# Moving the x1 sums, the first gate bank's copies and one weight-sum buffer in a convolution and gated feed-forward kernel

### Which function is being tuned?

```python
x = L0_attn_x                                   # (4, 4096, 1024)
x = layernorm(x + causal_conv(x, filt))         # filt: 2048 taps, by FFT in the reference
h = silu(x @ w1.T * w1_s) * (x @ w2.T * w2_s)   # 1024 -> 4096 (the gate)
h = gelu(h @ h1.T * h1_s)                       # 4096 -> 4096
h = gelu(h @ h2.T * h2_s)                       # 4096 -> 4096
x = layernorm(x + h @ w3.T * w3_s)              # 4096 -> 1024
```

### What does the change do?

- Pass one: `x1_sums(0, 0)` goes from behind the norm of the fourteenth convolution tile (n = 13) to the front of the last block (n = 12), `x1_sums(0, 1)` and `gate_wsum(0, 0)` to behind the statistics of tile 12. The statistics, `rstd`, norm and bf16 copy of the last tile (15) go into the first gate bank, interleaved with its copies, sums and silus.
- Pass two: the weight sums of bank 0 are kept in a cell of `R` that w3 has read, not in the second row of `ws`. The last two tiles of w3's second half use `ta` and `tbb` and not `c4` and `c3`; ScalarE's first copy waits for the norms of six of the eight tiles, and the last tile's `rstd` comes behind that copy.

```diff
-    def gwsum(p, r):
-        return 1 if p > 0 and r == 0 else r % 2
+    def gate_s(p, r, i):
+        if p > 0 and r == 0:
+            a, q = W3CELL[4]
+            return R[:, a, 4 * q + i, :]
+        return ws[:, r % 2, i * 512:(i + 1) * 512]
...
 # gate_wsum (VectorE); TensorE reads the same S[0] to S[3]
-            same = [u for u in range(r) if gwsum(p, u) == gwsum(p, r)]
-            if same:
-                v.wait_ge(s_gp, NGG * (p * NB + same[-1]) + GP3)
+            if p > 0 and r == 0:
+                v.wait_ge(s_pw3, p * 16 - 8)
+            elif r >= 2:
+                v.wait_ge(s_gp, NGG * (n - 2) + GP3)
...
 # VectorE, last convolution tiles
         for n, M in ((4, 6), (8, 8), (12, 10)):
+            if M == 10:
+                for i in range(4):
+                    v.wait_ge(s_x1T[i], 16)
+                x1_sums(0, 0)
             snapq(M)
...
             tile_stats(n)
+            if M == 10:
+                x1_sums(0, 1)
+                gate_wsum(0, 0)
             snapq(M + 1)
             norm(n)
...
             norm(n + 1)
-            if M == 10:
-                for i in range(4):
-                    v.wait_ge(s_x1T[i], 16)
-                x1_sums(0, 0)
             take(n + 2, M, 0)
...
             norm(n + 2)
-            if M == 10:
-                x1_sums(0, 1)
-                gate_wsum(0, 0)
             take(n + 3, M + 1, 0)
-            tile_stats(n + 3)
-            norm(n + 3)
+            if M < 10:
+                tile_stats(n + 3)
+                norm(n + 3)
...
 # VectorE, gate bank, behind the sum c4 + Y
                 if r > 0:
                     gate_sums(p, r - 1)
+                elif p == 0:
+                    tile_stats(NT - 1)
+                    norm(NT - 1)
                 gate(n, 1, V0, r, G11, r, c4, GV0)
...
 # VectorE, w3
-                    z = (c4, c3)[m % 2]
+                    z = (ta, tbb)[m % 2] if m % 16 >= 14 else (c4, c3)[m % 2]
...
 # ScalarE, last convolution tiles
-            rstd(n + 3)
-            x1_bf16(n + 3)
+            if M < 10:
+                rstd(n + 3)
+                x1_bf16(n + 3)
...
 # ScalarE, gate bank
                 elif p > 0:
-                    s.wait_ge(s_yn, 2 * p * NTP)
+                    s.wait_ge(s_yn, 2 * p * NTP - 4)
                 s.wait_ge(s_gp, NGG * n + GP1)
                 s.activation(c4, X, AF.Copy).then_inc(s_gt, 1)
+                if r == 0 and p > 0:
+                    rstd(NT + p * NTP - 1)
...
                 silu(c4, c4, r)
+                if n == 0:
+                    rstd(NT - 1)
                 if r > 0:
                     s.wait_ge(s_g, 4 * n)
+                elif p > 0:
+                    s.wait_ge(s_yn, 2 * p * NTP)
                 s.wait_ge(s_gp, NGG * n + GP7)
                 s.activation(ta, X, AF.Copy).then_inc(s_gt, 1)
+                if n == 0:
+                    x1_bf16(NT - 1)
...
-            for tl in range(NTP):
+            for tl in range(NTP - (p + 1 < NP)):
                 rstd(NT + p * NTP + tl)
```

More of the change, by code:

```diff
@@ L373, in tensor_program @@
                 a, b = wq[ka % NSLOT], wq[(ka + 1) % NSLOT]
-                e = ws[:, gwsum(p, r), :]
+                S = [gate_s(p, r, i) for i in range(4)]
                 X, Y, W, V0, V1, V2, V3 = (bank(7 * r + i) for i in range(7))
@@ L412, in tensor_program @@
                 t.wait_ge(s_tsum, 2 * (p + 1))
-                product(W, e[:, 0:512], tsum(0))
+                product(W, S[0], tsum(0))
                 t.wait_ge(s_gt, 3 * n + 1)
-                product(X, e[:, 512:1024], tsum(1), False)
+                product(X, S[1], tsum(1), False)
                 t.wait_ge(s_wq[(ka + 1) % NSLOT], 16 * ((ka + 1) // NSLOT + 1))
@@ L419, in tensor_program @@
                 t.wait_ge(s_gt, 3 * n + 2)
-                product(X, e[:, 1024:1536], tsum(2), False)
+                product(X, S[2], tsum(2), False)
                 room(4, s_g, 4 * n - 3)
@@ L427, in tensor_program @@
                 t.wait_ge(s_gc, 3 * n + 2)
-                product(W, e[:, 1536:2048], lambda ic: x1T(4 + ic, 1), False)
+                product(W, S[3], lambda ic: x1T(4 + ic, 1), False)
                 room(6, s_g, 4 * n - 2)
@@ L665, in gate_wsum @@
             n, k = p * NB + r, p * KPASS + 2 * r
-            h, e = wq[k % NSLOT], ws[:, gwsum(p, r), :]
-            quad = lambda u, i: u[:, i * 512:(i + 1) * 512]
+            h = wq[k % NSLOT]
+            A11, A12, A21, A22 = (h[:, i * 512:(i + 1) * 512] for i in range(4))
+            S = [gate_s(p, r, i) for i in range(4)]
             v.wait_ge(s_wq[k % NSLOT], 16 * (k // NSLOT + 1))
-            same = [u for u in range(r) if gwsum(p, u) == gwsum(p, r)]
-            if same:
-                v.wait_ge(s_gp, NGG * (p * NB + same[-1]) + GP3)
-            v.tensor_add(quad(e, 0), quad(h, 2), quad(h, 3))
-            v.tensor_sub(quad(e, 2), quad(h, 0), quad(h, 2))
+            if p > 0 and r == 0:
+                v.wait_ge(s_pw3, p * 16 - 8)
+            elif r >= 2:
+                v.wait_ge(s_gp, NGG * (n - 2) + GP3)
+            v.tensor_add(S[0], A21, A22)
+            v.tensor_sub(S[2], A11, A21)
             v.drain()
-            v.tensor_sub(quad(e, 1), quad(e, 0), quad(h, 0))
+            v.tensor_sub(S[1], S[0], A11)
             v.drain()
-            v.tensor_sub(quad(e, 3), quad(h, 1), quad(e, 1)).then_inc(s_gw, 1)
+            v.tensor_sub(S[3], A12, S[1]).then_inc(s_gw, 1)
         v.memset(eps[:], 1e-5).then_inc(s_eps, 1)
```

### What does the profiler show before the change?

How to read it: one execution, slowest core, us unless ns; L and a number is a source line. 1 busy time by engine, 2 the same in 40 slices (tenths; PEclk the granted TensorE clock), 3 DMA queues, 4 the chain that set the end, 5 groups by cost and what they waited for, 6 DMA issues and landing times.

```text
span 2468.8 us, 31424 instructions; the slowest of 8 cores (2460.5 to 2468.8 us)
## 1 busy us (share of the span) xinstructions
PE 2423.9 (98%) x11168; PEld 1094.3 (44%) x11168; DVE 1346.2 (55%) x2208; ACT 508.5 (21%) x764; POOL 209.9 (9%) x383
## 2 busy tenths in 40 slices
PE   8999899999999999999999899999999999999998
PEld 3444344444444444444444344444444444444443
DVE  7886666554544665454517666545454754545416
ACT  4432333221111111111100333211111111111100
POOL 0110000000000000000110000000000000000100
PEclk9999899999999999999999999999999999999999
DMA  6986355555555555555595355455444554445591
GB/s 183 237 234 147 74 79 85 86 86 87 90 89 86 86 87 91 87 86 87 86 190 133 78 86 85 78 88 90 87 86 87 89 90 86 86 87 90 96 197 69
DMA packets 89111, 256.06 MB, mean 104 GB/s; under 512 B 24688, under 2 KB 24816, under 8 KB 88960
## 3 DMA queue, kind: packets, MB, share of 16 engines
q0 software_dynamic: 54464, 198.27, 47.2%
q1 hardware_dynamic: 34352, 55.71, 7.2%
q10 hardware_dynamic: 144, 0.07, 0.0%
HBM read 413.40 MB, written 20.97 MB: 176 GB/s over the span
## 4 chain that ended last, share of the span: by engine, by line
PE 85%; DVE 5%; DMA 5%; DVEq 4%; issue 1%; ACT 1%; POOL 0%; SPq 0%; ACTq 0%; POOLq 0%
PE pp L473 61%; PE pp L401 9%; PE pp L394 8%; PE pp L496 4%; DMA s3b_sb<-s3b 2%; DMA stg<-x 1%; DVEq L584 1%; PE pp L283 1%; PE pp L284 1%; PE pp L285 1%; DVEq L883 1%; DMA Fst<-Ft 1%; DVE Rf L884 0%; DVEq L577 0%; DVEq L574 0%
## 5 line engine op out<-in xcount | busy, mean ns | idle before, releaser
L473 PE MATMUL pp<-R,ws 128*128 128x512 bf16 x5120 | 1146.8, 379 | 0.3 <-DVE ws L761 0.3
L473 PEld LDWEIGHTS pp<-R,ws 128*128 128x128 bf16 x5120 | 500.9, 98 | 604.6 <-issue 0.8
L758 DVE TENSOR_TENSOR ws<-wq 128x512 bf16<-128x512 bf16 x256 | 108.4, 424 | 704.6 <-DMA wq<-h 366.6
L473 PE MATMUL pp<-R,wq 128*128 128x512 bf16 x2048 | 483.8, 379 | 0.0
L473 PEld LDWEIGHTS pp<-R,wq 128*128 128x128 bf16 x2048 | 200.4, 98 | 241.6
L1141 POOL DMA_DIRECT2D wq<-h x256 | 135.7, 530 | 1410.1 <-PE pp L473 1355.7
L1046 ACT ACTIVATE tb<-pp 128x512 f32<-128x512 f32 x64 | 38.2, 597 | 1044.9 <-PE pp L473 1044.9
L401 PE MATMUL pp<-R,wq 128*128 128x512 bf16 x1024 | 244.2, 382 | 0.0
L1004 ACT ACTIVATE R<-tb,scl_sb 128x512 bf16<-128x512 f32 x256 | 177.4, 718 | 229.0 <-DVE tb L789 191.8
L496 PE MATMUL pp<-R 128*128 128x512 bf16 x1024 | 221.5, 379 | 0.1
L760 DVE TENSOR_TENSOR ws<-wq 128x1024 bf16<-128x1024 bf16 x256 | 175.2, 685 | 0.0
(11 more groups left out here) (118 smaller groups left out, 1649.2 us busy)
## 6 DMA issues: line engine op xcount, KB each, us to landing
wq<-h POOLq DMA_DIRECT2D x256, 512.0 KB, 5.5
wq<-w POOLq DMA_DIRECT2D x64, 512.0 KB, 5.3
stg<-x SPq DMA_DIRECT2D x40, 512.0 KB, 7.9
R<-w POOLq DMA_DIRECT2D x32, 512.0 KB, 21.2
stg<-x POOLq DMA_DIRECT2D x24, 512.0 KB, 9.3
x1f<-x1f SPq DMA_DIRECT2D x16, 512.0 KB, 4.3
Rf<-x1f SPq DMA_DIRECT2D x16, 512.0 KB, 24.7
out<-Rf SPq DMA_DIRECT2D x32, 256.0 KB, 2.2
```

What stands on the lines that cost most here:

```text
L473: mm = t.matmul(bank(7 * rr + j), w[:, b * 128:(b + 1) * 128], R[:, a, 4 * q + b, :], start=q == 0 and b == 0, stop=q == 3 and b == 3)
L758: v.tensor_add(e[:, 0:512], quad(0, 1), quad(3, 4))
```

### How long did it take before?

| what | before |
|---|---|
| time, median of 3 runs | 2472.52 us (2470.39 to 2905.75) |
| profiled execution: its own time | 2470.34 us |
| profiled execution: span of the slowest core (core 4) | 2468.8 us |
| spans of the 8 cores | 2460.5 to 2468.8 us, granted TensorE clock 0.993 to 0.995 |
| TensorE (PE) busy | 2423.9 us, 98% |
| VectorE (DVE) busy / ScalarE (ACT) busy | 1346.2 us, 55% / 508.5 us, 21% |
| TensorE waits, by releaser | gate bank on weight sums 11.6 us in 2 waits (longest 8.0); gate bank on ScalarE's copies 7.5 us in 3 waits (longest 4.3); the convolution on VectorE 18.5 us in 6 waits |
| a stretch of the chain in the hidden layers | 773.56 us for 3584 matmuls, 0.216 us each |

### What did the forecast say?

TensorE, busy 98% of the span, was taken to bound the kernel. Gains of 12.5 us in pass one and 4 in pass two were summed to 16.5, so 2472.5 - 16.5 = 2456 us, range 2450 to 2465.

### What happened to the run time?

Run time went down by 0.69%.

| what | before | after |
|---|---|---|
| time, median of 17 runs | 2471.75 us | 2454.16 us (lowest 2449.94) |
| ratio, with its 95% interval | | 0.9931 (0.992 to 0.9942) |
| profiled execution: time / span of core 4 | 2470.34 / 2468.8 us | 2451.48 / 2449.9 us |

The highest runs of either kernel (up to 2905.75 and 2909.05 us) are executions in which the cores of a die ran at a lower clock; the ratio leaves them out. The change makes the kernel 0.7% faster, 14 to 20 us by the interval.

A forecast was written before the change was run, and what follows sets the result against it.

The forecast's parts named there:

- Two waits, one behind the other: First gate bank of pass one: TensorE stops 8.01 us for the weight sums, then 4.27 us for the copy of bank X.
- Where the moved work would end: VectorE, pass one: moved sums all end near 243, ten microseconds before the convolution is done; last tile's sum taken near 255.
- the other outcome that the forecast named: Sums ahead of tile 12 make VectorE late for the convolution's last taps; TensorE stops some 6 us, clock falls: 2475 us.
- Pass one's gain: First gate bank of pass one: of 14.8 us lost, 2 given back, stated as a gain of 12.5 us.
- The third copy is late: First gate bank of pass one: last norm inside it, with two more ScalarE table changes, may delay this copy about 1 us.
- Half a microsecond of waiting for the first copy: First gate bank of pass one: copy of X starts near 255.3, behind tile 14's bf16 copy; TensorE waits about 0.5 us.
- The low clock: Pass one: four matmuls after the waits take as long as eight later, within 14.8 us lost; pass two: about 1 us.
- Pass two: Its first gate bank: 3.56 us wait for weight sums remains, 2.98 us copy wait and about 1 us low clock go: 4 us.
- The new place of pass two's first weight sums, in `R`: Pass two: the other room for these sums saves only 0.25 us, in the next bank.

### Why was the prediction right?

The forecast was 2456 us, 16.5 us less than the 2472.5 known then; the medians are 2471.75 and 2454.16, a ratio of 0.9931 (0.992 to 0.9942). The main cause: in the first gate bank of pass one TensorE no longer waits 8.01 us for the x1 sums and weight sums and 4.27 us for the copy of bank X, and the bank takes 14.03 us and not 27.92. That is 13.89 of the 18.90 us by which the profiled executions differ; with both moves of pass one and nothing of pass two the kernel took 2455.09 us against 2468.94. The first bank of pass two gives the rest, 23.04 to 18.03 us.

That the forecast lies so near is in part luck. The gains of the two banks, 18.9 us, were both put too small, at 16.5; the time gained by the ratio, 17 us, lies nearer, but its interval is 14 to 20. Nor do the forecast's own terms quite add up: for pass one it took 2 us that would still be lost off the 14.8 lost before, which is 12.8 and not 12.5, and the 0.25 us that it gave the new place of the weight sums is left out of its sum; as written, with 4 us for pass two, they make 17.05.

- **Two waits, one behind the other (right).** The prediction had both waits fall, as VectorE makes the sums while the convolution's last matmuls run and the last norm goes behind the copies. With the sums moved alone the bank fell to 19.74 us, and a wait of 4.00 us for the copy stayed; with the last norm moved alone it fell to 23.88, and the wait of 8.01 us for the sums stayed. Each move takes its own wait away.
- **Where the moved work would end (right, within about a microsecond).** It put the end of the weight sums near 243 and the last tile's sum near 255; the weight sums ended at 242.15, and the last tile's sum ran from 253.95 to 255.18. VectorE was idle enough there: from 225 us to the bank TensorE waited for nothing on core 4, and the convolution ended at 253.49 against 252.97, so the other outcome that the forecast named, 2475 us with TensorE stopped by a late VectorE, did not come about.
- **Pass one's gain (right in kind, too small: 12.5 forecast, 13.9 measured).** The forecast left 2 of 14.8 lost microseconds; 1.08 of 14.97 are left. The third copy is late by 0.92 us, as forecast (about one): on ScalarE it stands behind the last tile's `rstd` and a table load of 1.28 us for it, while the last norm and the load back to silu start later than the copy. Half a microsecond of waiting for the first copy, also forecast, did not come: that copy started at 254.62 and not at 255.3, in time.
- **The low clock (counted, and shown to be a cost of its own).** Of the 14.97 us lost before, 12.28 were idle and 2.7 were matmuls at a granted clock of 0.76 over the bank. With 56 throwaway matmuls filling the idle time and nothing else changed, the slow matmuls were gone (1.02 us for four, not 1.86), the clock was 1.00 and the bank took 26.39 us. With either move alone one long wait stays, and on the cores shown 2.8 and 2.6 us go to the low clock; with both 0.2 do. So the two gains, 8.2 and 4.0, are 13.9 together.
- **Pass two (right in kind, too small: 4 forecast, 5.0 measured).** On core 4 the wait of 3.56 us for the weight sums stayed (3.55) and the 2.98 us for the copy went, as forecast. The term that was mis-sized is the low clock: about 1 us was forecast, but the time lost to it fell by 2.0, from 3.55 us (10.09 less 6.54 idle) to 1.53 (5.08 less 3.55). Not forecast: on the five cores where the clock stayed up behind the weight sums, TensorE now waits 1.05 us for the third copy.
- **The new place of pass two's first weight sums, in `R` (right).** It was forecast to save only 0.25 us. With the earlier copy, and the weight sums left in the second row of `ws`, the bank took 17.58 us, as short as with them in `R`, and a wait of 0.25 us in the second bank was all that remained.

Something is given back. In the kernel after, four of the eight cores (2, 3, 6 and 7) wait 1.1 to 2.2 us in the second gate bank of pass one for a weight load; before, none did there. The last tile's f32 store now starts 1.2 us ahead of that load's issue (262.71 and 263.92 on core 4, which does not wait); before, it started ten microseconds ahead (267.25 and 277.29). With the sums moved alone no core waited for this load; with the last norm moved alone two did, and with both moves six. But with the throwaway matmuls, where the store starts 8.5 us ahead, two cores waited too, 0.4 and 0.8 us. What slows the load is open: the store is a candidate, and no run moved it by itself.

### What carries over to other kernels?

On an engine that is busy 98% of the time, look at the seams between stages: there the next stage's first inputs are made by engines that have time to spare (VectorE was busy 55%, ScalarE 21%), in an order set by the program and not by need. Sums whose inputs are long there go ahead of work that waits for the bottleneck engine, and a norm that nobody needs soon goes behind the copy that this engine needs next. Take waits away to the last one: here the idle time fell with each, the low clock behind them only when no long wait was left.

### What did the runs show of the hardware?

- In the first gate banks, on all eight cores of every trace, waits of 8.0 and 4.3 us were followed at once by matmuls at the 1.2 GHz level (some 0.43 us each), and waits of 1.05 us and less by matmuls at 2.4 GHz (0.216 us each). In between it went either way: behind a wait of 3.55 us in pass two of the kernel after the next eight matmuls took 1.89 us on core 0 and 3.56 on core 2, and behind the 4.0 us that stayed with the sums moved alone the next four took 1.02 us on core 6 and 1.87 on core 1. How long the low level lasted varied too: in one execution of the kernel before, behind the wait of 4.3 us for the copy, the next eight matmuls took 2.38 us on core 1 and 3.62 on core 0, and the bank 27.68 and 29.15 us, with the same waits. The Trainium skill, "TensorE: Matmul & The Clock Gate" ("Wait — 56ns, not 53.3ns?"), gives 426.7 and 215.7 ns from start to start at 512 columns for the two levels; these traces agree (0.43 and 0.216 us).
- Switching ScalarE from silu to the log and exponential and back cost one table load of 1.28 us each way, with 0.02 us between the silu's end and the load and 0.01 us behind it; the switch to the log, in the kernel after:

```profile
259.12 0.72 ACT L1024 ACTIVATE tb<-tb,scl_sb 128x512 f32<-128x512 f32 x1
259.86 1.28 ACT L949 ACT_TABLE_LOAD   x1
261.15 0.30 ACT L949 ACTIVATE mv<-mv,eps 128x1 f32<-128x1 f32 x1
```

The Trainium skill, "ScalarE: Activation LUTs" ("What ACT_TABLE_LOAD costs"), gives 1283 ns for the load, which agrees, and some 1380 ns of drain beside it for each switch, which this trace of the kernel after does not show.
